# Twelve-layer decoder on one core: the eight-expert layer computed from a token list sorted by expert

## The edit

Stage 8 builds a list of (token, expert) rows sorted by expert, each expert's part filled up to a multiple of 128, in 23 tiles of 128 rows (2048 rows are used at most, and 8 experts can round up). Two small matmuls count each token's place, VectorE turns the counts into places and into the expert of each tile. GpSimd sends the normalised rows to the list in DRAM by 16 indirect DMAs of 128 rows; SyncE reads each tile's expert number into a register and fetches that expert's up weights, down weights and bias (2 MB) into one of three buffers, and the tile's rows. TensorE transposes the rows, and runs 8 chunks of two up matmuls of 128 columns and one down matmul of 256. Each tile's result goes to a second list in DRAM; after the last, 16 indirect DMAs fetch each token's two results, which VectorE scales and adds to x. The output bias is added ahead of the tiles, the next layer's row statistics are taken behind each token block, and the list is filled with zeros once, early in the program (3 MB written).

```diff
+        list_in = nc.dram_tensor("list_in", (23 * P, DM), F32, kind="Internal").ap()
+        list_out = nc.dram_tensor("list_out", (23 * P, DM), F32, kind="Internal").ap()
-        takes_stats = (0, 1, 3, 6, 7, 10)
+        takes_stats = (0, 1, 3, 6, 7, 8, 10)
...
+            if alpha is not None:
+                dve_places(R)          # in the ranking: about 20 small steps, each after the last
...
+        def pe_counts():
+            pe.wait_ge(sel_ready, 1)
+            pe.matmul(PJ[1][:, 0:B * E8], before16[:, :], sel8, start=True, stop=True)
+            pe.matmul(PJ[2][:, 0:B * E8], ones16[:, :], sel8, start=True, stop=True).then_inc(counts_ready, 1)
...
+        def pe_tiles8():
+            def transposed(i):
+                pe.wait_ge(rows_in[i % 4], 16 * (i // 4 + 1))
...
+                for k in range(DC):
+                    last = pe.transpose(psum[6 + i % 2][:, k * P:(k + 1) * P], list8[:, i % RING8, k * P:(k + 1) * P],
+                                        ident[:, :])
+                last.then_inc(rowsT_ready, 1)
+            def up(i, f):
+                v = i * 8 + f
+                if f == 0:
+                    pe.wait_ge(weights_in[i % 3], 16 * (i // 3 + 1))
+                    pe.wait_ge(rowsT_done, i + 1)
+                if v >= 4:
+                    pe.wait_ge(gelu8_done, v - 3)
+                for k in range(DC):
+                    last = pe.matmul(psum[f % 4][:, 0:P], fc1[i % 3][:, k, f * P:(f + 1) * P], list8T[:, i % 2, k, :],
+                                     start=(k == 0), stop=(k == DC - 1))
+                last.then_inc(up8_ready, 1)
+            def down(i, f):
+                if f == 0 and i >= 2:
+                    pe.wait_ge(y8_ready, i - 1)
+                pe.wait_ge(gelu8_done, i * 8 + f + 1)
+                last = pe.matmul(psum[4 + i % 2][:, 0:DM], hid8[:, i % 2, f, :], fc2[i % 3][:, f, :],
+                                 start=(f == 0), stop=(f == 7))
+                if f == 7:
+                    last.then_inc(down8_ready, 1)
+            pe.wait_ge(bias_seen, 4)
+            transposed(0)
+            for i in range(TILES8):
+                for f in range(8):
+                    up(i, f)
+                    if f >= 2:
+                        down(i, f - 2)
+                    elif i:
+                        down(i - 1, f + 6)
+                    if f == 4 and i + 1 < TILES8:
+                        transposed(i + 1)
...
+        def dve_tiles8():
...
+            for b in range(B):
+                dve.wait_ge(fetched[b], 16 * K8)
+                for k in range(K8):
+                    dve.scalar_tensor_tensor(x[:, b, :], got8[:, b, k, :], gain8[:, k, b:b + 1], x[:, b, :],
+                                             ALU.mult, ALU.add).then_inc(dve_own, V.up())
+                    dve.wait_ge(dve_own, V.now())
+                dve_stats(b)
+        def pool_tiles8():
+            pool.wait_ge(zeroed, 16)
+            pool.wait_ge(rows_known, 1)
+            for k in range(K8):
+                for b in range(B):
+                    pool.indirect_dma_start(
+                        list_in[:, :], bass.IndirectOffsetOnAxis(ap=place8i[:, k * B + b:k * B + b + 1], axis=0),
+                        rows8[:, b, :], None, bounds_check=TILES8 * P - 1, oob_is_err=False).then_inc(sent, 16)
+            for i in range(TILES8):
+                pool.wait_ge(y8_ready, i + 1)
+                pool.dma_start(list_out[i * P:(i + 1) * P, :], y8[:, i % 2, :]).then_inc(y8_stored[i % 2], 16)
+            for r in range(2):
+                pool.wait_ge(y8_stored[r], 16 * ((TILES8 + 1 - r) // 2))
+            for b in range(B):
+                for k in range(K8):
+                    pool.indirect_dma_start(
+                        got8[:, b, k, :], None, list_out[:, :],
+                        bass.IndirectOffsetOnAxis(ap=place8i[:, k * B + b:k * B + b + 1], axis=0),
+                        bounds_check=TILES8 * P - 1, oob_is_err=False).then_inc(fetched[b], 16)
+        def sp_tiles8():
+            def weights(i):
+                expert = sp.value_load(tile_ofi[0:1, i:i + 1], min_val=0, max_val=E8 - 1)
+                if i >= 3:
+                    sp.wait_ge(down8_ready, i - 2)
+                sp.dma_start(fce[i % 3], D["fce"][bass.ds(expert, 1)].rearrange("e p n -> (e p) n")
+                             ).then_inc(weights_in[i % 3], 16)
+            def rows(i):
...
+                sp.dma_start(list8[:, i % RING8, :], list_in[i * P:(i + 1) * P, :]).then_inc(rows_in[i % 4], 16)
+            sp.wait_ge(tiles_known, 1)
+            for i in range(3):
+                weights(i)
+            sp.wait_ge(sent, 16 * K8 * B)
+            for i in range(4):
+                rows(i)
+            for i in range(3, TILES8):
+                if i + 1 < TILES8:
+                    sp.wait_ge(rowsT_ready, i - 2)
+                    rows(i + 1)
+                weights(i)
...
-                    pe_ffn(s8)
-                    pe_output_bias()
+                    pe_counts()
+                    pe_output_bias()
+                    pe_tiles8()
```

More of the change, by code:

```diff
@@ L8 @@
-from contextlib import ExitStack, contextmanager
+from contextlib import ExitStack, contextmanager, nullcontext
 import numpy as np
@@ L171, in build @@
         loaded = {s: sem(f"loaded_{s}") for s in
-                  ("x", "const", "rest", "ctx", "w0", "w0_0", "w0_1", "w0_2", "w0_3", "w1", "w2", "w3", "w5a", "w5b", "w6", "w7", "w8", "w8a", "w8b", "w9", "w11", "w11a", "w11b")}
+                  ("x", "const", "rest", "ctx", "w0", "w0_0", "w0_1", "w0_2", "w0_3", "w1", "w2", "w3", "w5a", "w5b", "w6", "w7", "w8", "w9", "w11", "w11a", "w11b")}
         stored = sem("stored")
+        zeroed = sem("zeroed")
+        sel_ready, counts_ready = sem("sel_ready"), sem("counts_ready")
+        rows_known, tiles_known = sem("rows_known"), sem("tiles_known")
+        bias_seen = sem("bias_seen")
+        sent = sem("sent")
+        weights_in = [sem(f"weights_in{r}") for r in range(3)]
+        rows_in = [sem(f"rows_in{i}") for i in range(4)]
+        rowsT_ready, rowsT_done = sem("rowsT_ready"), sem("rowsT_done")
+        up8_ready, gelu8_done = sem("up8_ready"), sem("gelu8_done")
+        down8_ready, y8_ready = sem("down8_ready"), sem("y8_ready")
+        y8_stored = [sem(f"y8_stored{r}") for r in range(2)]
+        fetched = [sem(f"fetched{b}") for b in range(B)]
         passed = sem("passed")
@@ L223, in dve_norm @@
             dve.wait_ge(dve_own, V.now())
[L224 to L227, removed]
+            with (nullcontext() if s == 8 else V.loop(B // 4, 0)) as i:
+                for b, q in ([(b, b % 4) for b in range(B)] if s == 8 else [(i * 4 + q, q) for q in range(4)]):
+                    if s == 8:
+                        dst = rows8[:, b, :]
+                    elif natural is None:
                         dve.wait_ge(xnt_ready.sem, xnt_ready.at(b - 3))
@@ L248, in pe_norm @@
         def pe_norm(s, step=1):
-            with pe.Fori(0, B // 4) as i:
-                for q in range(4):
-                    b = i * 4 + q
+            with (nullcontext() if s == 8 else pe.Fori(0, B // 4)) as i:
+                for b, q in ([(b, b % 4) for b in range(B)] if s == 8 else [(i * 4 + q, q) for q in range(4)]):
                     pe.wait_ge(xn_ready.sem, xn_ready.at(b + 1))
@@ L255, in pe_norm @@
                     for c in range(DC):
-                        rows = xn4[:, q, c::2] if step == 2 else xn4[:, q, c * P:(c + 1) * P]
+                        if s == 8:
+                            rows = rows8[:, b, c * P:(c + 1) * P]
+                        else:
+                            rows = xn4[:, q, c::2] if step == 2 else xn4[:, q, c * P:(c + 1) * P]
                         last = pe.transpose(psum[3 + q][:, c * P:(c + 1) * P], rows, ident[:, :])
@@ L996, in dve_route @@
                 dve.wait_ge(dve_own, V.now())
+        E8, K8 = 8, 2
+        TILES8 = K8 * B + E8 - 1
+        rows8 = work[:, 2560:4608].rearrange("p (b n) -> p b n", b=B)
+        sel8 = work[:, 7552:7584].bitcast(BF16)
+        counts8 = work[:, 7584:7648]
+        upto8 = work[:, 7648:7712]
+        again8 = work[:, 7712:7776]
+        places8 = work[:, 7776:7840].rearrange("p (b e) -> p b e", b=B)
+        full8 = work[:, 7840:7848]
+        full8i = work[:, 7848:7856].bitcast(I32)
+        ends8 = work[:, 7856:7864]
@@ new lines, in build @@
+        place8 = work[:, 7864:7880].rearrange("p (k b) -> p k b", k=K8)
+        place8i = work[:, 7880:7896].bitcast(I32)
+        tile_at = work[0:1, 7896:7896 + TILES8]
+        tile_of = work[0:1, 7936:7936 + TILES8]
+        tile_ofi = work[0:1, 7968:7968 + TILES8].bitcast(I32)
+        gain8 = work[:, 8000:8016].rearrange("p (k b) -> p k b", k=K8)
+        picked8 = work[:, 8016:8080].rearrange("p (b e) -> p b e", b=B)
+        below8 = work[0:1, 2048:2048 + TILES8 * E8].rearrange("p (i e) -> p i e", i=TILES8)
@@ new lines, in build, with dve_places @@
```

(110 more changed lines are left out.)

49 lines of the change are left out of this document (29 added, 20 removed).

## The computation

```python
def _moe_forward(x, gate_w, gate_b, fc1_w, fc1_b, fc2_w, fc2_b, alpha):   # E=8, K=2, H=256, F=1024
    xf = x.reshape(-1, H)                                # 1024 tokens
    logits = xf @ gate_w + gate_b
    top_val, top_idx = jax.lax.top_k(logits, K)
    gate_score = jax.nn.softmax(top_val, axis=-1)
    onehot = jax.nn.one_hot(top_idx, E, dtype=xf.dtype)
    comb = jnp.einsum('tk,tke->et', gate_score, onehot) * alpha[:, None]
    def body(acc, p):
        w1, b1, w2, b2, w = p
        h = jax.nn.gelu(xf @ w1 + b1, approximate=False)
        y = h @ w2 + b2
        return (acc + y * w[:, None], None)
    out, _ = jax.lax.scan(body, jnp.zeros_like(xf), (fc1_w, fc1_b, fc2_w, fc2_b, comb))

x = x + _L2_ffn_ref(_layernorm(x), ...)                  # layer 8
```

## Where the time went without the edit

| what | value |
|---|---|
| median of 3 runs | 2701.46 us |
| span of the profiled execution | 2701.4 us |
| TensorE matmul busy | 2497.5 us (92%), 12409 records |
| VectorE, ScalarE, GpSimd busy | 1163.0, 840.3, 418.1 us |
| chain of waits: TensorE's share | 87% of the span |
| chain of waits: up line L1263, down line L1242 (both shared by three feed-forward stages) | 19%, 14% |
| mean granted TensorE clock | 0.954 of full |
| moved by DMA | 69.30 MB, mean 26 GB/s |

### One profiled run, no edit

One profiled execution on the slowest core, in us unless ns is written; L12 is line 12 of the kernel. 1 busy time (PEld: TensorE's weight loads), 2 busy tenths in 40 slices (PEclk: granted clock), 3 DMA queues, 4 the chain that ended last, 5 costly groups with the idle time before them and its releaser, 6 DMA issues.

```text
span 2701.4 us, 37628 instructions
## 1 busy us (share of the span) xinstructions
PE 2497.5 (92%) x12409; PEld 1904.0 (70%) x12409; DVE 1163.0 (43%) x2294; ACT 840.3 (31%) x2747; POOL 418.1 (15%) x432
## 2 busy tenths in 40 slices
PE   7999899889898699799899998999999879979998
PEld 7999777566676465688879897666666548845555
DVE  4445466542666554455544444000000357642222
ACT  2222255531555332355422222222212224411111
POOL 0111243410332111233301110000000012200000
PEclk9999899889999799899999998999999879979999
DMA  8000100000200010300010001000010000001111
GB/s 252 1 0 0 37 1 0 0 1 0 80 0 0 24 35 12 125 0 0 0 69 0 0 1 45 32 31 31 31 35 27 0 0 0 0 12 35 35 35 39
DMA packets 21632, 69.30 MB, mean 26 GB/s; under 512 B 4472, under 2 KB 9537, under 8 KB 18113
## 3 DMA queue, kind: packets, MB, share of 16 engines
q1 hardware_dynamic: 21568, 68.48, 7.3%
HBM read 67.42 MB, written 1.05 MB: 25 GB/s over the span
## 4 chain that ended last, share of the span: by engine, by line
PE 87%; DVE 5%; issue 4%; POOL 1%; ACT 1%; DVEq 0%; DMA 0%; ACTq 0%; POOLq 0%; SPq 0%
PE bank L1263 19%; PE bank L1242 14%; PE bank L350 10%; PE bank L407 6%; PE bank L359 4%; PE bank L652 4%; PE bank L396 3%; PE bank L677 3%; PE bank L372 3%; PE bank L660 3%; PE bank L1167 2%; PE bank L645 2%; PE bank L673 2%; PE bank L311 2%; PE bank L1179 1%
## 5 line engine op out<-in xcount | busy, mean ns | idle before, releaser
L1263 PE MATMUL bank<-xnT,arena_a 128*128 128x512 f32 x704 | 320.9, 599 | 8.4 <-DVE work L972 7.7
L836 ACT ACTIVATE work<-bank,work 128x128 f32<-128x128 f32 (+1 forms) x640 | 240.7, 387 | 221.8 <-DVE work L764 221.8
L1242 PEld LDWEIGHTS bank<-arena_b,work 128*128 128x128 f32 x1024 | 194.2, 190 | 82.8 <-issue 57.4
L1263 PE MATMUL bank<-xnT,arena_b 128*128 128x512 f32 x512 | 241.7, 596 | 3.1 <-DVE work L972 3.1
L1242 PE MATMUL bank<-arena_b,work 128*128 128x256 f32 x1024 | 241.7, 379 | 2.1 <-ACT work L1294 2.1
L1263 PEld LDWEIGHTS bank<-xnT,arena_a 128*128 128x128 f32 x704 | 137.0, 195 | 141.3 <-issue 127.8
L350 PE MATMUL bank<-work,arena_a 128*128 128x256 f32 x1024 | 233.7, 382 | 1.5 <-ACT xnT L244 1.5
L350 PEld LDWEIGHTS bank<-work,arena_a 128*128 128x128 f32 x1024 | 195.7, 192 | 29.1 <-ACT xnT L244 2.3
L1343 DVE SCALAR_TENSOR_TENSOR x<-bank,small,x 128x256 f32<-128x256 f32 x64 | 26.6, 477 | 418.6 <-PE bank L1242 418.6
L304 POOL TENSOR_TENSOR work<-work,small 128x512 f32<-128x512 f32 x98 | 102.0, 1041 | 649.2 <-DVE small L298 649.2
L1294 ACT ACTIVATE work<-bank,small 128x512 f32<-128x512 f32 x128 | 87.5, 687 | 333.0 <-PE bank L1263 333.0
(11 more groups left out here) (248 smaller groups left out, 4326.0 us busy)
## 6 DMA issues: line engine op xcount, KB each, us to landing
arena_b<-in_fc SPq DMA_DIRECT2D x16, 1024.0 KB, 6.9
arena_a<-in_tiles SPq DMA_DIRECT2D x14, 768.0 KB, 4.2
arena_a<-in_codes SPq DMA_DIRECT2D x8, 384.0 KB, 3.4
arena_a<-in_scales SPq DMA_DIRECT2D x8, 384.0 KB, 4.0
arena_a<-in_wq SPq DMA_DIRECT2D x4, 512.0 KB, 10.7
arena_a<-in_wk SPq DMA_DIRECT2D x4, 512.0 KB, 11.4
arena_a<-in_wv SPq DMA_DIRECT2D x4, 512.0 KB, 11.5
arena_a<-in_wo SPq DMA_DIRECT2D x4, 512.0 KB, 11.9
```

The source lines that it names most:

```text
L836: last = act.activation(PR4[:, g % 4, cols], SC4[g % 4][:, cols], ACT.Exp, bias=smax4[:, g % 4, j:j + 1], scale=scale, accum_out=sums32[:, ...
L1242: last = pe.matmul(bank[:, (t % 2) * DM:(t % 2 + 1) * DM], hid[:, f % 2, t * P:(t + 1) * P], c.down[r][:, f, :], start=(opens and t % 2 == ...
L1263: last = pe.matmul(bank[:, :], c.up[r](g, f, k), xnT[:, k, h * 512:(h + 1) * 512], start=(k == 0), stop=(k == DC - 1))
```

## Forecast, written ahead of the run

TensorE was taken to bound the expert layer. Places 7, scatters and first rows 34, tiles 171, lower clock 4, end 30, less 3 for row statistics, give 243 us against 456, a gain of 213: 2490 us, range 2455 to 2550.

## Measured

Run time went down by 8.4%.

The changed kernel takes 2475.82 us (median of 4 runs, 2472.64 to 2479.96) against 2702.47 us of the kernel before (median of 4): a ratio of 0.9159, with a 95% interval of 0.9146 to 0.9172. The profiled execution spans 2474.7 us, against 2701.4.

A forecast was written before the change was run, and what follows sets the result against it.

The forecast's parts named there:

- TensorE bounds the layer before and the tiles after: Expert layer: TensorE works without gaps at full clock before, 456 us in all; after, weights hide behind its tiles.
- A tile costs 7.4 us, 23 of them 171 us, and the lower clock at their start 4 us more: Expert tiles: eight chunks 7.0 us plus transposes 0.44 us each tile, 171 us for 23; lower clock at start, 4 us.
- Weights keep up, because queued 2 MB transfers land 4.5 us apart: Weight fetches during the tiles: with three buffers, the 49 MB of weights hide behind TensorE.
- The places take 7 us, then 30 to 35 us pass until the tiles start: Ahead of the tiles: some twenty small VectorE steps, 7 us; then 16 scatters and the first rows' fetch, 34 us summed.
- the second term: Ahead of the tiles: 16 scatters at 1.5 us each, first rows' fetch behind 6 MB of weights, 30 to 35 us.
- The last store and 16 gathers with their adds take 30 us; row statistics taken in the layer give back 3: Layer's end: last store, 16 gathers and adds cost about 30 us; eight row statistics less in the next stage save 3.
- the strongest: Tiles and indirect DMAs: 8 us weight wait per tile, 5 us per DMA, 184 and 112 us more, 2785 us; slower 0.03.
- the weaker one: Scatters and gathers: an indirect DMA at 3 us would cost 48 us more and end at 2540 us; no own chance.

## Afterwards

### Why the prediction was right

Forecast were 2490 us within 2455 to 2550, and faster; measured are 2475.8 us. The main cause of the outcome is the arithmetic left out: the experts' matmuls take 168.8 us in place of 445.8, because 23 tiles of 128 rows are computed and not the equal of 64. It is shown by running the tile loop 64 times: with the full arithmetic the same list form took 2776.4 us, 72 us more than the kernel before, and each of the 41 added tiles cost 7.25 us. So the layer's 225.6 us are 297.1 us of work left out, less 71.5 us that the list form would cost at the full row count.

**TensorE bounds the layer before and the tiles after.** Right. With the weights of 20 of the 23 tiles not fetched, DMA fell from 92% to 11% busy while the tiles ran, and the layer took 246.5 us against 246.7 with them.

**A tile costs 7.4 us, 23 of them 171 us, and the lower clock at their start 4 us more.** Measured are 7.20 us per tile and 168.8 us in all; beyond 23 x 7.20 there are 3.2 us for the lower clock (0.50 of full from 1726 to 1731 us) and the first chunk, which waits for its Gelu. The pieces of a chunk were sized right (0.44 and 0.43 us). The transposes of a tile's rows were mis-sized: four records were counted, two per transpose as for a matmul, and the trace has two, 0.22 us and not 0.44. That is 5 us over 23 tiles, and the trace of the kernel before could have told it, as it shows 16 records for the 16 transposes of the normalised rows:

```profile
1677.45 3.68 PE L257 MATMUL bank<-ident,work 128*128 128x128 f32 x16 [4.18 <-DVE work L232]
```

**Weights keep up, because queued 2 MB transfers land 4.5 us apart.** Right in what followed. (The 4.5 us are the difference of two times from issue to landing; the two were issued 0.5 us apart, so they landed 5.0 us apart.)

**The places take 7 us, then 30 to 35 us pass until the tiles start.** Together 41 us were set down. From where the first up matmul used to be, 3.0 us behind the logits, to where it is now are 33.7 us: 6.1 us to the first scatter and 27.6 from there on. The places were sized right; the second term was too large. An indirect DMA was guessed at 1.5 us and is 1.28, so 16 take 20.5 us and not 24. The rest was put down to 6 MB of weights ahead of the rows, but scatters and weights move at the same time and end nearly together: the third tile's weights have landed at 1721.6 us, the last scatter at 1724.1. With plain DMAs for the scatters alone, the start was 0.7 us shorter; with two of the three weight fetches put behind the rows alone, 2.2 us; with both, 9.6 us.

**The last store and 16 gathers with their adds take 30 us; row statistics taken in the layer give back 3.** From the last down matmul to the last add are 27.3 us. From the last add to the reciprocal of layer 9's row statistics are 1.8 us in place of 4.5, so 2.7 us came back; this is read from the two timelines, no run isolates it. With plain fetches the stretch from the last down matmul to layer 9's reciprocal was 18.5 us in place of 29.0, so 10.5 us of it are there because the gathers are indirect.

**The ways to the other side:** the strongest needed some 8 us of exposed fetching per tile and 5 us per indirect DMA, the weaker one 3 us per indirect DMA. None came. Three buffers hid 2 MB per tile behind 7.2 us: each transfer is issued when the tile three places ahead is done, 12.5 us before its own tile's first up matmul (two tiles of 7.2 us less the two chunks by which the up part runs ahead), and landed within 8.5 to 10.8 us, with 92% of the DMA engines' time in use. By this estimate less than 2 us were to spare.

In sum the stretch from the first up matmul to the end of the output bias was set at 456 us before (455.3 measured) and at 243 after, a gain of 213; it gained 228. The forecast was too slow by 15 us there: 7 us at the start, 5 in the transposes, 1 in the rest of the tiles, 3 in the last store and the gathers, less 1 us in the other two terms. The large terms all erred to the same side, so nothing large cancelled. Not foreseen were small shifts that add up to 1.5 us by luck: the gate 2.6 and layers 0 to 7 2.4 us longer, layer 9 3.2 and the rest 0.3 us shorter. The shift of layer 9 goes with the clock and comes and goes between traces.

### What to carry to other kernels

Computing each expert for its own tokens is worth the share of rows left out at TensorE's pace, less the price of routing through DRAM. Here that price is some 51 us paid once (34 us at the start, 15 us at the end, 3 us at the gate, the last of which may be the clock and not the change) and 0.3 us for each tile of 7.2 us, for its transposes and narrower matmuls. The break-even comes from the tile price: the 226 us that the change brings with 23 tiles are the price of 31 more, so by this estimate it would have brought nothing at 54. Where two things fill the same gap, such as 16 indirect DMAs issued by GpSimd and a large weight prefetch, taking one away shows next to nothing (0.7 and 2.2 us here); take both away (9.6 us) before calling either free.

### What the runs showed of the hardware

An indirect DMA of 128 rows of 1 KB holds GpSimd for 0.97 to 1.0 us (the first of a row up to 1.23) and follows the last by 1.28 us (scatter) or 1.31 us (gather); the scatters kept this pace beside 6 MB of weights and beside 2 MB. A plain DMA of 128 rows was issued each 0.53 us, and two plain ones of 1024 rows took 2.0 us together. The Trainium skill, "DMA: Bandwidth & Descriptors", in its section on the anatomy of one DMA on the GpSimd path, calls descriptor generation "small, variable"; these traces don't show what GpSimd does while it issues, but with indirect DMAs in a row its issuing is the limit (29.0 us at the layer's end, and 18.5 with plain ones). The same section gives a fit of 2.0 us plus bytes over 436,000 per us, which for the last store of 128 KB is an estimate of 2.3 us; the trace agrees, with 2.2 us from issue to landing (2.0 to 2.6 in the variants). The instruction that waits for it starts later: 3.0 us after the store's issue where it is an indirect gather (2.9 to 3.4 in the variants), 2.3 us where it is a plain fetch.

A DMA's landing depends on what else is queued. The same store of 128 KB took 8.4 us (median) while 2 MB of weights were fetched for each tile and 2.0 us where they were not. And 2 MB of rows issued about 1 us ahead of 6 MB of weights landed after 23.8 us, with 2 MB of weights behind them after 14.9 us: issuing first did not keep the way free.

TensorE's clock did not rise as early as before in one stretch, the gate's matmuls. Windows of the kernel before, then of the kernel after, over the transposes of the normalised rows and the gate's matmuls:

```profile
1677.00:1682.00 5.00, 3.90 (x18) 3.35 (x18) 2.88 (x8) 3.07 (x8) 0.00 (x0) 0.52 0.98 227
1682.00:1686.00 4.00, 3.66 (x32) 3.57 (x31) 0.23 (x1) 0.00 (x0) 0.00 (x0) 0.91 0.92 353
```

```profile
1679.00:1684.00 5.00, 4.00 (x18) 3.62 (x18) 2.51 (x8) 3.05 (x8) 0.00 (x0) 0.50 0.95 247
1684.00:1691.00 7.00, 6.64 (x32) 6.54 (x31) 0.22 (x1) 0.00 (x0) 0.00 (x0) 0.50 0.51 195
```

The same 32 records of the gate ran mostly at 2.4 GHz before and at 1.2 GHz after, and the stretch from the row statistics to the logits was 11.8 to 12.2 us in all seven traces of the changed kernel and its variants, against 9.5 us in the one trace of the kernel before. In layer 9 it is the other way round: before, the clock was 0.50 in the first 10 us of the layer (2148.5 to 2158.5); in the kernel after it was full from 1930.3 us on, 5 us into the layer, though TensorE had stood still for 30 us. But there it varies between traces of nearly the same code. With plain DMAs alone and with the second and third tile's weights later alone, the clock stayed at 0.50 for the first 10 us and layer 9 took 57.0 and 56.9 us; with both edits, and in the other four traces, it took 54.1 to 54.3 us. The length of the standstill doesn't decide it: 20 us came before a late rise (plain DMAs alone) and before an early one (both edits), and so did 30 us. What moves the rise was not isolated.
